# A vision tower's delta rule: GpSimd's causal masks moved behind the substitution, all one-head copies of the keys on ScalarE

### What does this kernel compute?

```python
h = L0_tok(x)                                       # Scharr edges of the gray image: 256 tokens x 256 channels
h = h + L0_attn(layernorm(h))                       # causal linear attention, 16 heads of 16
h = h + L0_ffn(layernorm(h))
h = h + L1_attn(layernorm(h))                       # the delta rule, below
h = h + L1_ffn(layernorm(h))                        # 8 experts, the best 2 of each token

# L1_attn: q, k, v = silu(short_conv(x @ W)), 16 heads of 16; q, k are normed; beta = sigmoid(x @ Wb)
def step(S, inp):
    q_t, k_t, v_t, b_t = inp
    v_new = (v_t - einsum('bhd,bhdm->bhm', k_t, S)) * b_t[..., None]
    S = S + einsum('bhd,bhm->bhdm', k_t, v_new)
    return (S, einsum('bhd,bhdm->bhm', q_t, S))
```

### Which lines change?

The masks wait on GpSimd until the last step of image 3's substitution. ScalarE makes all eight one-head copies of the keys for every image; those of GpSimd and VectorE, and the waits for them, are gone.

```diff
--- before.py
+++ after.py
@@ -156,8 +156,6 @@
         self.s_ktok = sem("g_k_tok_ready")
         self.s_akv = sem("g_ak_and_bv_ready")
         self.s_kh = sem("g_k_one_head_by_scalar")
-        self.s_khp = sem("g_k_one_head_by_pool")
-        self.s_khv = sem("g_k_one_head_by_vector")
         self.s_kkp = sem("g_kk_in_psum")
         self.s_kk = sem("g_kk_weighted")
         self.s_kst = sem("g_kk_stored")
@@ -176,7 +174,7 @@
 
         if n >= 1:
             sc.wait_ge(self.s_kkp, n)
-        for h in range(HB // 2):
+        for h in range(HB):
             last = self.nc.scalar.activation(k_head[:, :, h, :], self.k[n], mybir.ActivationFunctionType.Copy,
                                              scale=self.shared["head_sum"][:, h:h + 1])
         last.then_inc(self.s_kh, 1)
@@ -194,22 +192,6 @@
         self.nc.scalar.activation(self.k_norm[:, :, :], self.sums[:, :, 1, :], mybir.ActivationFunctionType.Sqrt
                                   ).then_inc(self.s_norm, 1)
 
-
-    def one_head_pool(self, pool, n, k_head):
-        if n >= 1:
-            pool.wait_ge(self.s_kkp, n)
-        for h in range(HB // 2, HB):
-            last = self.nc.gpsimd.tensor_scalar(k_head[:, :, h, :], self.k[n],
-                                                self.shared["head_sum"][:, h:h + 1], None, mybir.AluOpType.mult)
-        last.then_inc(self.s_khp, 1)
-
-
-    def one_head_vector(self, dve, n, k_head):
-        dve.wait_ge(self.s_kkp, n)
-        for h in range(HB // 2, HB):
-            last = self.nc.vector.tensor_scalar(k_head[:, :, h, :], self.k[n],
-                                                self.shared["head_sum"][:, h:h + 1], None, mybir.AluOpType.mult)
-        last.then_inc(self.s_khv, 1)
 
     def sums_out(self, dve, n):
         dve.wait_ge(self.s_sum, n + 1)
@@ -286,10 +268,6 @@
     def gram(self, pe, n, k_head):
 
         pe.wait_ge(self.s_kh, n + 1)
-        if n < self.EARLY:
-            pe.wait_ge(self.s_khp, n + 1)
-        else:
-            pe.wait_ge(self.s_khv, n + 1 - self.EARLY)
         if n >= 1:
             pe.wait_ge(self.s_kk, n)
         for c in range(CT):
@@ -688,20 +666,12 @@
                     nc.gpsimd.tensor_tensor(h0b[:, bass.ds(n * NT, NT), :], h0[:, :, :],
                                             bout[:, :].unsqueeze(1).to_broadcast([P, NT, C]),
                                             ALU.add).then_inc(s_h0b, 1)
-                if b == NB:
-
-                    pool.wait_ge(s_f, FP * NB)
-                    pool.wait_ge(s_act, 1)
-                    path.one_head_pool(pool, 0, k_head)
                 if c:
                     rsqrt_ln(norms[1], p, s_stat2, s_var2, s_rstd2)
                     nc.gpsimd.tensor_tensor(h1b[:, :, :], h1[:, :, :], fb[:, :].unsqueeze(1).to_broadcast([P, NT, C]),
                                             ALU.add).then_inc(s_h1b, 1)
                 if c:
                     rsqrt_ln(norms[2], p, s_stat3, s_var3, s_rstd3)
-                if b == NB:
-                    pool.wait_ge(s_act, 2)
-                    path.one_head_pool(pool, 1, k_head)
                 if a and n >= BY_ROOT:
                     apart(pool, idle_pool, s_qkss, at(n, 1))
                     nc.gpsimd.tensor_scalar(qkss2[:, :], qkss[:, :], 1e-24, None, ALU.max).then_inc(s_qkmax, 1)
@@ -1571,6 +1541,8 @@
 
                     pool.wait_ge(path.s_kkp, NB)
                     nc.gpsimd.memset(inv[1][:, :, :], 0.0).then_inc(s_eye, 1)
+
+            pool.wait_ge(s_inv[ON_VECTOR[-1]], 2 * STEPS)
             for n in range(NB):
                 for i in range(GROUPS):
                     mask(n, i)
@@ -1660,7 +1632,6 @@
 
             DO = {"w": w_ready, "v": v_ready, "t": v_tokens, "s": scan, "e": o_ready, "n": o_var, "q": o_normed,
                   "a": residual, "l": normed}
-            path.one_head_vector(dve, 2, k_head)
             path.sums_out(dve, 1)
             path.weights(dve, 1)
             path.weigh(dve, 1)
@@ -1670,7 +1641,6 @@
 
             between = {slot: (step, dve, n, *to) for slot, step, n, *to in (
                 (1, path.sums_out, 2), (3, path.weights, 2), (5, path.weigh, 2), (7, path.kk_out, 2, kk),
-                (9, path.one_head_vector, 3, k_head),
                 (11, path.sums_out, 3), (13, path.weights, 3), (16, path.weigh, 3), (19, path.kk_out, 3, kk))}
             first = [x for x in FIRST if x[0] in DO]
             between.update({AT[j]: (DO[x[0]], *x[1:]) for j, x in enumerate(first)})
```

### What does the profiler show before the change?

How to read it: one execution, slowest core, us unless ns; L and a number is a source line. 1 busy time by engine, 2 the same in 40 slices (tenths; PEclk the granted TensorE clock), 3 DMA queues, 4 the chain that set the end, 5 groups by cost and what they waited for, 6 DMA issues and landing times. The chain is left out here.

```text
span 674.2 us, 8451 instructions; the slowest of 8 cores (671.6 to 674.2 us)
## 1 busy us (share of the span) xinstructions
PE 483.4 (72%) x3300; PEld 350.0 (52%) x3300; DVE 416.4 (62%) x843; ACT 197.0 (29%) x341; POOL 178.7 (26%) x194
## 2 busy tenths in 40 slices
PE   1668769679669668655747305259888699999997
PEld 1334446456446446444423102147677588888886
DVE  6245755656972873879699999994444433334322
ACT  0126016125222511455639501100011321322221
POOL 0201000251325104152478999200000021010100
PEclk9976759689788757866769755777995888999999
DMA  6500001000000000011222105023260000100000
GB/s 156 131 26 23 1 1 48 1 17 1 0 17 1 0 9 8 0 48 31 64 62 52 15 0 124 1 63 95 55 197 1 17 17 0 33 1 16 1 17 16
DMA packets 52440, 23.05 MB, mean 34 GB/s; under 512 B 38943, under 2 KB 50737, under 8 KB 52401
## 3 DMA queue, kind: packets, MB, share of 16 engines
q1 hardware_dynamic: 52180, 22.46, 13.2%
q10 hardware_dynamic: 221, 0.06, 0.1%
HBM read 16.22 MB, written 6.29 MB: 33 GB/s over the span
## 5 line engine op out<-in xcount | busy, mean ns | idle before, releaser
L2190 PE MATMUL m_pH<-lanes_then_lead_in,head_then_expert_weights 128*128 128x256 f32 x256 | 63.9, 395 | 0.0
L2094 DVE SCALAR_TENSOR_TENSOR m_acc<-m_pY,m_gate,m_acc 128x256 f32<-128x256 f32 x56 | 24.5, 480 | 62.2 <-PE m_pY L2199 62.2
L2199 PE MATMUL m_pY<-head_then_expert_weights,m_hid 128*128 128x256 f32 x256 | 61.5, 384 | 0.0
L54 POOL TENSOR_TENSOR idle_pool<-idle_pool 1x1 f32<-1x1 f32 x14 | 5.1, 368 | 209.7 <-DVE ln_mv L791 208.1
L825 DVE TENSOR_TENSOR att<-p_b,causal 128x768 f32<-128x768 f32 x32 | 30.4, 951 | 40.9 <-PE p_b L1197 40.9
L2190 PEld LDWEIGHTS m_pH<-lanes_then_lead_in,head_then_expert_weights 128*128 128x128 f32 x256 | 49.5, 197 | 8.0 <-issue 1.4
L2199 PEld LDWEIGHTS m_pY<-head_then_expert_weights,m_hid 128*128 128x128 f32 x256 | 49.2, 193 | 6.9
L1197 PE MATMUL p_b<-feats 64*128 64x256 f32 (+1 forms) x256 | 42.6, 470 | 13.2 <-DVE att L825 12.8
L2135 ACT ACTIVATE m_hid<-m_pH,m_bi 128x256 f32<-128x256 f32 x64 | 26.8, 470 | 84.9 <-PE m_pH L2190 84.9
L1197 PEld LDWEIGHTS p_b<-feats 64*128 64x128 f32 x256 | 30.9, 261 | 29.3 <-DVE att L825 16.7
L1557 POOL TENSOR_TENSOR d_qk_causal<-d_qk_causal,causal 128x512 f32<-128x512 f32 x32 | 45.0, 1443 | 0.0
(11 more groups left out here) (269 smaller groups left out, 1065.0 us busy)
## 6 DMA issues: line engine op xcount, KB each, us to landing
head_then_expert_weights<-in_w_in SPq DMA_DIRECT2D x1, 2048.0 KB, 11.8
head_then_expert_weights<-in_w_dn SPq DMA_DIRECT2D x1, 2048.0 KB, 17.4
xin<-in_x SPq DMA_DIRECT2D x12, 132.0 KB
xin<-in_x SPq DMA_DIRECT2D x24, 65.0 KB
scr_lanes_k<-d_kk_of_chunks SPq DMA_DIRECT2D x3, 512.0 KB, 2.7
scr_h<-h SPq DMA_DIRECT2D x4, 256.0 KB, 2.1
lanes_then_lead_in<-scr_lanes_k SPq DMA_DIRECT2D x8, 128.0 KB, 3.7
d_inverse_wide<-scr_lanes_y SPq DMA_DIRECT2D x8, 128.0 KB, 3.7
```

What stands on the lines that cost most here:

```text
L2190: last = mm(pH[e % 2][:, f, :], wi[:, e, c, f * P:(f + 1) * P], xT[parity][:, c, :], start=(c == 0), stop=(c == CT - 1))
L2199: last = mm(pY[e % 2][:, t, :], hid[:, e % 2, c, t * P:(t + 1) * P], wd[:, e, c, :], start=(c == 0), stop=(c == CT - 1))
```

### How long did it take before?

| | us |
|---|---|
| time, median of 3 runs | 674.89 (674.53 to 688.76) |
| the profiled execution, its own time | 675.98 |
| its span, slowest of 8 cores | 674.2 |
| busy PE / DVE / ACT / POOL | 483.4 / 416.4 / 197.0 / 178.7 |
| front | 0 to 311 |
| substitution | 311 to 457.4 |
| POOL's 32 masks | 380.7 to 425.7 |
| scan | 457 to 520 |
| back | about 537 to the end |

### What was expected?

The prediction took VectorE to bound the kernel where the change acts, its substitution stretched by GpSimd's masks. Its terms summed as 31 + 6 - 4.5 - 1.5 = 31 us gained, giving 644 us, range 638 to 652 us.

### Faster or slower?

Change in run time: -4.8%.

The kernel took 642.86 us as a median of 4 runs against 674.71 us: a ratio of 0.952, 95% interval 0.9472 to 0.9568, so about 32 us less. One of the 4 runs fell in a slower state, 674.03 us with the cores of one die at a lower granted clock, and the ratio leaves it out; the other three took 641.0, 641.16 and 644.56 us. The profiled execution took 641.0 us, with a span of 639.0 us on core 0.

What follows compares the result with a forecast made beforehand.

Steps and rivals of the forecast that it cites:

- The masks held back: Substitution on VectorE: 36 instructions beside GpSimd's masks should take about 14 us instead of 45, 31 us gained.
- new waiting: Image 0's substitution, ending earlier, meets its store and reload: about 2 us of waiting, 1.5 in the sum.
- The masks beside the scan cost nothing there: Scan: VectorE operations read one operand from PSUM, so no stretching was expected from masks beside them.
- The forecast's own way to no gain: Some 25 scan operations wait over 1 us, front delay doubles, reload hides most gain: about 676 us; within 2%, chance 0.03.
- The product that it took for the first reader of the masks: Scan: first product reading the masks starts at 488.4 us, 31 us after the substitution's end; image 0's masks last 11.
- VectorE's own one-head copies: VectorE loses copies of 4.87 and 3.40 us; after a new wait some 6 us of gain remain.
- The wait for ScalarE's norm: VectorE's wait for ScalarE's norm and table load takes back part of the copies' gain, leaving some 6 us.
- ScalarE's doubled copies in the front: Tail of the first stage: two sets of 2.54 us stand ahead of copies the last layer's chain needs; costs 4 to 5 us.

### Why was the prediction right in its sum, and which terms were off?

It said 644 us (638 to 652), and the kernel took 642.86 us, for 674.71 before. The main cause is the one that it named: GpSimd's masks ran beside VectorE's substitution, and a VectorE step with both operands in SBUF took about as long as a mask, 1.25 to 1.7 us in place of 0.2 to 0.6; only four of the 36 steps there, one of them begun before the first mask, took 0.4 to 0.6 us. With the masks' wait alone, the copies left as before, the kernel took 640.55 us, all of the gain; the substitution went from 146.2 to 112.4 us. With the whole change, but clears of the same tiles early in the place where the masks had been, the kernel took 639.2 us and the substitution 108.25 us, for 108.02 with the place left empty. The clears keep GpSimd busy for 39.95 of 43.0 us there and read nothing. So it is the two engines' reading at once that costs. The Trainium skill, SBUF — State Buffer, "Who interferes with whom", says that a VectorE instruction with two SBUF inputs contends with a GpSimd instruction that reads SBUF, and not with one that only writes it; the runs agree on both points.

Term by term:

- **The masks held back: forecast 31 us gained, less 1.5 us of new waiting; measured 33.9.** The mechanism was right, the size too small. The 36 VectorE steps that took 45 us beside the masks were put at 14 us without them; the first 36 of the 121 instructions that follow GpSimd's own substitution now take 11.3 us, from 382.0 to 393.3 us. And the waiting for the inverse of image 0 to come back from DRAM, about 2 us in the text and 1.5 in the sum, did not come: in the 42.9 us of these 121 instructions VectorE was busy for 41.87.
- **The masks beside the scan cost nothing there: right.** The stretch of the scan took 81.5 us after and 81.6 before, and its VectorE operations that multiply or subtract a product in PSUM 0.67 to 0.69 us in both. The forecast's own way to no gain, the scan's operations waiting for masks, did not come, and the trace before already spoke against it: `kk_out`, which reads one operand from PSUM too, took 1.27 us for two beside GpSimd's steps and 1.28 us for two with GpSimd idle. The same section of the Trainium skill's SBUF — State Buffer says that a VectorE instruction with at most one SBUF input does not contend with GpSimd, outside the modes that use both ports; these rows agree. The product that it took for the first reader of the masks, at 488.4 us, is that of the carried state; the first that reads them started at 489.47 us, and after the change at 457.00, some 22 us after image 0's masks were done, by an estimate from the mean of 1.23 us a mask.
- **VectorE's own one-head copies, which took 8.27 us: forecast 6 us gained, measured 4.3.** The substitution fell from 112.36 us with the masks' wait alone to 108.02 us when these copies were taken away too. The wait for ScalarE's norm, which was to take part of the 8.27 us back, came: 2.37 us, for 0.29 before. So, counted from the start of the stage, VectorE reaches image 3's sums 5.7 us sooner (30.9 for 36.6 us), as forecast. What was not counted, as the traces before and after read: GpSimd's own substitution, which waits for its data from DRAM, begins only 2.1 us sooner (15.4 for 17.5 us) and so stands beside more of VectorE's steps. That reading was not tested by itself.
- **ScalarE's doubled copies in the front: forecast 4 to 5 us lost, measured 4.45** (48.38 to 52.83 us in the tail of the front). `onT`, behind the first set, came 2.45 us later in this tail, and VectorE's wait for `raw`, behind the second, grew from 2.58 to 4.89 us. With the front's copies shared again and the rest of the change kept, the tail took 48.38 us and the kernel 636.02 us.

So the copies, half of the change, bring nothing: 4.4 us gained in the substitution, 4.45 lost in the front, and with them alone the kernel took 675.17 us, a ratio of 0.9992 (0.9971 to 1.0014). They are two unlike halves, though: with the masks waiting in both, moving VectorE's copies and leaving the front's shared took the kernel from 640.55 to 636.02 us. That the sum came out close is in part luck, as terms were off in opposite directions, the masks by 4.4 us too little, VectorE's copies by 1.7 us too much. By stages the gain is 33.9 + 4.3 - 4.45 = 33.8 us; the runs show about 32, and the three that this rests on, 641.0 to 644.56 us, lie further apart than the difference.

### What carries over to other kernels?

Where two engines run side by side and one of them sets the pace, compare the same instruction with and without the other beside it, in the same trace: here steps of 60 elements stood in it at 1.28 us and at 0.21. If both read two operands from SBUF, try moving the one that has time beside work that has an operand in PSUM; here it cost nothing there. Taking a copy from an engine that is busy pays only if the engine that gets it has a wait to spare at that place: ScalarE had one in the substitution, where 4.3 us were gained, and not enough of one in the front's tail, where 4.45 were lost.

### What did the runs show of the hardware that was not expected?

How unevenly the two engines share: beside VectorE's steps the 32 masks took 45.02 us, 1.41 each, and beside the scan 39.30 us, 1.23 each, so GpSimd's time grew by 15%, while most of VectorE's steps took three to six times as long. In the masks' 45 us VectorE ended 36 instructions, so about one step got in per mask, whether it had 31 elements or 252. Beside GpSimd's own substitution, where its two instructions of the moment took 0.84 and 0.99 us, a VectorE step of 252 elements took 1.07 us, for 1.66 beside a mask and 0.57 without. Shorter GpSimd instructions thus went with shorter waits; splitting the masks was not tried.

Nor are clears harmless to every VectorE instruction. In the kernel after, a small VectorE instruction with one operand from SBUF took as long as GpSimd's clear beside it, and 0.18 us ten microseconds later, with GpSimd idle:

```profile
320.17 1.07 DVE L210 TENSOR_SCALAR g_q_eps<-g_sums 128x32 f32<-128x32 f32 x1
320.25 0.95 POOL L1531 MEMSET m_wo_and_h<- 128x1024 f32 x1
...
330.89 0.18 DVE L210 TENSOR_SCALAR g_q_eps<-g_sums 128x32 f32<-128x32 f32 x1
```

That the one waited for the other is read from these rows alone; no run tested it.
